# Two groups of four heads write their value products into one output bank of an attention kernel

**Trace summary.** How to read it: one execution, slowest core, us unless ns; L and a number is a source line. 1 busy time by engine, 2 the same in 40 slices (tenths; PEclk the granted TensorE clock), 3 DMA queues, 4 the chain that set the end, 5 groups by cost and what they waited for, 6 DMA issues and landing times.

```text
span 422.1 us, 6259 instructions
## 1 busy us (share of the span) xinstructions
PE 358.8 (85%) x2308; PEld 182.3 (43%) x2308; DVE 225.9 (54%) x708; ACT 215.9 (51%) x447; POOL 22.4 (5%) x42
## 2 busy tenths in 40 slices
PE   4679699978975979999879886998987999899796
PEld 1454355533322444445444323473473343433464
DVE  5676256651408559477775203036177666761651
ACT  3324366578502476466555636618503687676421
POOL 2113000000300003000010001000100100000000
PEclk9788899999988689999998889999996599999689
DMA  7636200000630004300000000000300400000000
GB/s 211 163 96 232 76 2 3 3 2 1 137 88 0 3 8 138 83 3 3 1 3 2 3 0 0 2 0 0 90 23 3 109 8 4 1 3 0 2 25 25
DMA packets 15447, 16.44 MB, mean 39 GB/s; under 512 B 3661, under 2 KB 13810, under 8 KB 15418
## 3 DMA queue, kind: packets, MB, share of 16 engines
q1 hardware_dynamic: 11986, 12.30, 9.8%
q0 software_dynamic: 2208, 3.46, 3.5%
q10 hardware_dynamic: 1224, 0.30, 0.3%
HBM read 4.78 MB, written 0.52 MB: 13 GB/s over the span
## 4 chain that ended last, share of the span: by engine, by line
PE 60%; ACT 14%; DVE 12%; DMA 5%; issue 5%; ACTq 2%; SPq 1%
PE PS L980 10%; PE PS L957 8%; PE PS L923 6%; ACT PR L670 5%; DVE nmax L1274 5%; DMA QA<-nrows 4%; PE PS L1106 4%; PE PS L874 3%; PE PS L1124 3%; PE PS L1102 3%; PE PS L990 3%; PE PS L959 2%; PE PS L1178 2%; PE PS L888 2%; PE PS L878 2%
## 5 line engine op out<-in xcount | busy, mean ns | idle before, releaser
L1274 DVE TENSOR_REDUCE nmax<-PS 128x2 f32<-128x308 f32 (+4 forms) x256 | 113.5, 479 | 82.7 <-PE PS L927 40.8
L670 ACT ACTIVATE PR<-PS 128x512 f32<-128x512 f32 (+3 forms) x256 | 122.2, 516 | 65.5 <-PE PS L961 33.5
L957 PE MATMUL PS<-QA,KS 75*128 75x512 bf16 x192 | 64.4, 340 | 12.7 <-ACT PR L670 6.6
L923 PE MATMUL PS<-KS,QA 72*128 72x154 bf16 (+4 forms) x256 | 65.8, 285 | 10.7 <-DVE nmax L1274 7.4
L923 PEld LDWEIGHTS PS<-KS,QA 72*128 72x128 bf16 x256 | 26.4, 104 | 47.4 <-DVE nmax L1274 25.9
L980 PE MATMUL PS<-PR,V 128*9 128x512 f32 x256 | 35.2, 622 | 0.6 <-ACT PR L670 0.6
L957 PEld LDWEIGHTS PS<-QA,KS 75*128 75x128 bf16 x192 | 19.2, 100 | 33.9 <-ACT PR L670 20.1
L927 PE MATMUL PS<-causal_b,ident_b 128*128 128x128 bf16 x128 | 29.6, 233 | 0.0
L961 PE MATMUL PS<-causal_tb,ident_b 128*128 128x128 bf16 x128 | 28.6, 225 | 0.0
L660 ACT ACTIVATE O<-PS 128x512 f32<-128x512 f32 x24 | 14.3, 595 | 27.5 <-PE PS L980 27.3
L957 PE MATMUL PS<-QA,K 75*128 75x512 bf16 x64 | 26.6, 431 | 1.9 <-ACT PR L670 1.6
(11 more groups left out here) (164 smaller groups left out, 478.4 us busy)
## 6 DMA issues: line engine op xcount, KB each, us to landing
QA<-parts SPq DMA_DIRECT2D x36, 128.0 KB
wl<-in_late SPq DMA_DIRECT2D x4, 665.5 KB, 6.2
QA<-parts POOLq DMA_DIRECT2D x18, 128.0 KB, 4.5
KS<-parts SPq DMA_DIRECT2D x12, 128.0 KB
KS<-parts POOLq DMA_DIRECT2D x6, 128.0 KB, 6.0
cst<-in_consts SPq DMA_DIRECT2D x1, 552.0 KB, 5.4
X<-in_x SPq DMA_DIRECT2D x2, 256.0 KB, 4.6
out_x<-X SPq DMA_DIRECT2D x2, 256.0 KB, 2.3
```

Of the source, the lines that this page charges most:

```text
L670: nc.scalar.activation(PRv[0:rows, N % 2, hh, at:at + S - q0], bank(T_BANKS[tj % 2], rows, S - q0, q0), ACT.Exp).then_inc(probs, 1)
L923: last = mm(bank(bk, P, w, w * i), q, keys, start=True, stop=layer == CROSS1)
L957: last = mm(bank(bk, rows, S - q0, q0), keys, QAv[0:TOP, b, h, q0:S], start=True, stop=layer == CROSS1)
L1274: nc.vector.tensor_reduce(nmax[:, N % 2, at:at + len(ts)], PS[:, S_BANKS[sj % 3], 0:w * len(ts)].rearrange("p (t k) -> p t k", k=w), AX.X, ...
```

**Timings so far.**

| | before |
|---|---|
| time, median of 3 runs | 427.1 us (425.6 to 430.59) |
| the profiled execution | 424.13 us, span 422.1 us, mean granted clock 0.914 |
| PE busy | 358.8 us (85%) |
| DVE (VectorE) busy | 225.9 us (54%) |
| ACT (ScalarE) busy | 215.9 us (51%) |
| chain that ended last, by engine | PE 60%; ACT 14%; DVE 12%; DMA 5%; issue 5% |
| chain, value products L980 | 10% |
| chain, transposes L990 | 3% |

**Computes.**

```python
# q, k, v: [batch, 16 heads, tokens, 8]
att  = einsum('bhsd,bhtd->bhst', q, k) / sqrt(8)     # plus the masks
prob = softmax(att, axis=-1)
out  = einsum('bhst,bhtd->bhsd', prob, v)
out  = out.transpose(0, 2, 1, 3).reshape(2, 512, 128)
```

**Modification.** Two items of one batch form a pair. The odd group goes first, with values of 18 columns (nine zeros, eight values, one), and starts the bank; the even group goes second, with 9 columns, and accumulates onto rows 0 to 8. The copy, the transposes and the reciprocal are issued once per pair, after the second item; the reciprocal has twice the elements, and there are still two multiplications. The value products themselves stay as many, with the same 512-wide moving side. The values are stored as 27 columns per pair of heads, so the copies that fill them are split in two, and zeros are filled as well.

```diff
-OUT_IN = {v_slots(n)[-1] + 1: n for n in T_SLOT}
+OUT_IN = {v_slots(n)[-1] + 1: n // 2 for n in T_SLOT if n % 2}
...
-            return (layer,) + divmod(n, QUADS)
+            b, i = divmod(n, QUADS)
+            return layer, b, QUAD[i]
...
-                    act.wait_ge(pv_mm, E + 1)
+                    act.wait_ge(pv_mm, 2 * E + 2)
...
-                nc.scalar.activation(VS[:, tiles(b), :, 0:HD],
-                                     bank(SIDE[1]).rearrange("p (t h d) -> p t h d", t=TB, h=H), ACT.Copy).then_inc(v_ready, 1)
+                v = bank(SIDE[1]).rearrange("p (t g i h d) -> p (t g) i h d", t=TB, g=PAIRS, i=2, h=4)
+                to = VS[:, tiles(b)].rearrange("p t g h c -> p (t g) h c")
+                for i in range(2):
+                    last = nc.scalar.activation(to[:, :, :, half(i)], v[:, :, i], ACT.Copy)
+                last.then_inc(v_ready, 1)
...
-                    if N >= 1:
-                        pe.wait_ge(o_ready, N)
+                    if N >= 2 and N % 2 == 0:
+                        pe.wait_ge(o_ready, N // 2)
+
+                cols, n = (slice(HD + 1, VW), 2 * HD + 2) if g % 2 else (slice(0, HD + 1), HD + 1)
...
-                    last = mm(PS[32 * head:32 * head + HD + 1, PV_BANK, q0:S], v,
-                              PRv[0:rows, N % 2, head, at:at + S - q0], start=j == 0, stop=j == len(jobs) - 1)
+                    last = mm(PS[32 * head:32 * head + n, PV_BANK, q0:S], v, PRv[0:rows, N % 2, head, at:at + S - q0],
+                              start=g % 2 == 1 and j == 0, stop=g % 2 == 0 and j == len(jobs) - 1)
...
-                r = rden[:, N % 2, :, :]
-                link(nc.vector.reciprocal(r, v[:, :, :, HD]))
-                nc.vector.tensor_tensor(U[:, tiles(b), 4 * HD * g:4 * HD * g + 4 * HD].rearrange("p t (h d) -> p t h d", d=HD),
-                                        v[:, :, :, 0:HD], r.unsqueeze(3).to_broadcast([P, TB, 4, HD]), ALU.mult)\
-                    .then_inc(ao_ready, 1)
+                r = rden[:, N % 2, :, :, :]
+                link(nc.vector.reciprocal(r, v[:, :, :, HD:2 * HD + 2:HD + 1]))
+                for i in range(2):
+                    at = 4 * HD * (g - g % 2 + i)
+                    last = nc.vector.tensor_tensor(U[:, tiles(b), at:at + 4 * HD].rearrange("p t (h d) -> p t h d", d=HD),
+                                                   v[:, :, :, (HD + 1) * i:(HD + 1) * i + HD],
+                                                   r[:, :, :, i].unsqueeze(3).to_broadcast([P, TB, 4, HD]), ALU.mult)
+                last.then_inc(ao_ready, 1)
...
             for b in range(B):
                 for j in range(2):
-                    nc.vector.tensor_copy(V1[:, b, j, :, 0:HD],
-                                          bank(T_BANKS[1], KT, KV * HD, KV * HD * (2 * b + j)).rearrange("p (h d) -> p h d", d=HD))
-                    last = nc.vector.tensor_tensor(V0[:, b, j, :, 0:HD],
-                                                   bank(PV_BANK, KT, D, D * (2 * b + j)).rearrange("p (h d) -> p h d", d=HD), bias, ALU.add)
+                    for i in range(2):
+                        nc.vector.tensor_copy(V1[:, b, j, :, half(i)],
+                                              halves(bank(T_BANKS[1], KT, KV * HD, KV * HD * (2 * b + j)))[:, :, i, 0])
+                        last = nc.vector.tensor_tensor(V0[:, b, j, :, :, half(i)], halves(bank(PV_BANK, KT, D, D * (2 * b + j)))[:, :, i],
+                                                       halves(bv_b[0:KT, :])[:, :, i], ALU.add)
```

More of the change, by code:

```diff
@@ L54 @@
 QUADS = H // 4
+PAIRS = QUADS // 2
+QUAD = (1, 0, 3, 2)
+VW = 3 * (HD + 1)
 ITEMS = B * QUADS
@@ L234, in build @@
         K1 = sb("K1", [P, KV, B * SC], BF16)
-        VS = sb("VS", [P, NT, H, HD + 1])
-        V0 = sb("V0", [KT, B, 2, H, HD + 1])
-        V1 = sb("V1", [KT, B, 2, KV, HD + 1])
+        VS = sb("VS", [P, NT, PAIRS, 4, VW])
+        V0 = sb("V0", [KT, B, 2, PAIRS, 4, VW])
+        V1 = sb("V1", [KT, B, 2, PAIRS, VW])
         PR = sb("PR", [P, 2 * 4 * 1280])
@@ L244, in build @@
         RSTD, VAR2, RMS, LOGV, GSUM, GINV = range(6)
-        rden = sb("rden", [P, 2, TB, 4])
+        rden = sb("rden", [P, 2, TB, 4, 2])
         nmax = sb("nmax", [P, 2, 16])
@@ L369, in place, with half @@
             layer, n = divmod(N, ITEMS)
-            return (layer,) + divmod(n, QUADS)
+            b, i = divmod(n, QUADS)
+            return layer, b, QUAD[i]
+        def half(i):
+            return slice((HD + 1) * 2 * i, (HD + 1) * 2 * i + HD)
         def s_index(N, hh=0, k=0):
@@ L564, in fill @@
                     ins.then_inc(pool_fills, 1)
-            fill(V0[:, :, :, :, HD], 1.0, last=False)
-            fill(V1[:, :, :, :, HD], 1.0)
+            for V_, of in ((V0, ()), (V1, ())):
+                whole = V_[:].rearrange("p b j g h c -> p (b j g h) c") if V_ is V0 else V_[:].rearrange("p b j g c -> p (b j g) c")
+                fill(whole[:, :, HD + 1:2 * HD + 2], 0.0, last=False)
+                fill(whole[:, :, HD:VW:2 * HD + 2], 1.0, last=V_ is V1)
             stack_dmas(pool, SP_K0, (2,))
@@ L576, in _ @@
             pool.wait_ge(pool_fills, fills[0])
-            fill(VS[:, :, :, HD], 1.0)
+            whole = VS[:].rearrange("p t g h c -> p (t g h) c")
+            fill(whole[:, :, HD + 1:2 * HD + 2], 0.0, last=False)
+            fill(whole[:, :, HD:VW:2 * HD + 2], 1.0)
             pool.wait_ge(pool_fills, fills[0])
@@ L899, in s_job @@
                     stream(STREAM_S[N], bk)
-                if g == hh == k == 0:
+                if N % QUADS == hh == k == 0:
                     wait_stacked(pe, q_split(layer, b))
@@ L970, in pass_v @@
                     pe.wait_ge(probs, t_index(N) + T_PER[layer])
-                    if N >= 1:
-                        pe.wait_ge(o_ready, N)
+                    if N >= 2 and N % 2 == 0:
+                        pe.wait_ge(o_ready, N // 2)
+                cols, n = (slice(HD + 1, VW), 2 * HD + 2) if g % 2 else (slice(0, HD + 1), HD + 1)
                 for head in range(4):
                     if layer == SELF:
-                        v = VS[:, TB * b + j, 4 * g + head, :]
+                        v = VS[:, TB * b + j, g // 2, head, cols]
                     elif layer == CROSS0:
-                        v = V0[:, b, j, 4 * g + head, :]
+                        v = V0[:, b, j, g // 2, head, cols]
                     else:
-                        v = V1[:, b, j, g, :]
-                    last = mm(PS[32 * head:32 * head + HD + 1, PV_BANK, q0:S], v,
-                              PRv[0:rows, N % 2, head, at:at + S - q0], start=j == 0, stop=j == len(jobs) - 1)
+                        v = V1[:, b, j, g // 2, cols]
+                    last = mm(PS[32 * head:32 * head + n, PV_BANK, q0:S], v, PRv[0:rows, N % 2, head, at:at + S - q0],
+                              start=g % 2 == 1 and j == 0, stop=g % 2 == 0 and j == len(jobs) - 1)
                 if j == len(jobs) - 1:
@@ L1042, in ffn0_in @@
             def ffn0_in(b):
-                pe.wait_ge(ao_ready, ITEMS + QUADS * (b + 1))
+                pe.wait_ge(ao_ready, ITEMS // 2 + PAIRS * (b + 1))
                 transposes(U, side(0, aoT_ready, b + 1), b, aoT_mm)
@@ L1071, in ffn1_in @@
             def ffn1_in(b):
-                pe.wait_ge(ao_ready, 2 * ITEMS + QUADS * (b + 1))
+                pe.wait_ge(ao_ready, ITEMS + PAIRS * (b + 1))
                 transposes(U, side(0, aoT_ready, B + b + 1), b, aoT_mm)
@@ L1114, in outputs @@
                     if b == 0:
-                        pe.wait_ge(o_ready, 2 * ITEMS)
+                        pe.wait_ge(o_ready, ITEMS)
                 k = TB * b + t
@@ L1143, in shared @@
                     pe.wait_ge(in_tail, 16 * 5)
-                    pe.wait_ge(o_ready, 3 * ITEMS)
+                    pe.wait_ge(o_ready, 3 * ITEMS // 2)
                 else:
@@ L1290, in rows_of_heads @@
             def rows_of_heads(N):
-                _, b, g = place(N)
+                _, b, g = place(2 * N)
                 dve.wait_ge(oT_mm, N + 1)
                 v = PS[:, SIDE[0], :].rearrange("p (t h c) -> p t h c", t=TB, c=32)
-                r = rden[:, N % 2, :, :]
-                link(nc.vector.reciprocal(r, v[:, :, :, HD]))
-                nc.vector.tensor_tensor(U[:, tiles(b), 4 * HD * g:4 * HD * g + 4 * HD].rearrange("p t (h d) -> p t h d", d=HD),
-                                        v[:, :, :, 0:HD], r.unsqueeze(3).to_broadcast([P, TB, 4, HD]), ALU.mult)\
-                    .then_inc(ao_ready, 1)
+                r = rden[:, N % 2, :, :, :]
[6 more added lines that the diff above has]
+                last.then_inc(ao_ready, 1)
             def attention_slot(slot):
@@ L1345, in prep_self @@
                 ts = tiles(b)
-                dve.wait_ge(ao_ready, QUADS * (b + 1))
+                dve.wait_ge(ao_ready, PAIRS * (b + 1))
                 link(nc.vector.tensor_tensor(X[:, ts, :], X[:, ts, :], U[:, ts, :], ALU.add))
```

(13 more changed lines are left out.)

**Predicted.** Waits were taken to run mostly along TensorE in the first and self attentions, alternating between ScalarE's exponentials and TensorE in the last. 8.2 - 1 - 1, about 6 us less, gave 421 us, range 416.5 to 425.5 us.

**Effect.** The edit saved 2.7% of the run time.

The changed kernel took 416.98 us, the median of 4 runs (415.65 to 417.48), beside 427.0 us for the kernel before in the same comparison (425.6 to 430.59): ratio 0.9732, 95% interval 0.9684 to 0.978. The profiled execution took 416.67 us, its span is 414.9 us at a mean granted clock of 0.925 (before 422.1 us at 0.914).

A forecast was written before the change was run, and what follows sets the result against it.

The forecast's parts named there:

- sum of what leaves the chain: Over all three attentions, four pairs at 1.16 us and eight at 0.44 us: at most 8.2 us leave the chain.
- a pair saves 0.44 us of transposes in the first attention, and the same in the self attention: First attention: an item's four transposes take 0.44 us of the chain, the copy runs beside TensorE; the self attention assumed alike.
- a pair saves 1.16 us in the last attention, less 1 us in all: Last attention: copy 0.50 us plus four transposes 0.66 us leave per pair; 1 us comes off for waits on ScalarE's exponentials.
- The term that was mis-sized: Self attention: assumed like the first attention, copy running beside TensorE, so only 0.44 us of transposes leave the chain per pair.
- What was added: Ends of stages some 0.3 us longer, self values' copy split, extra context additions and copies hidden: 1 us for all.
- The range: Whole kernel: 416.5 to 425.5 us; faster by over 1% 0.65, within 1% 0.28, slower by over 1% 0.07.

**Why the prediction had the direction right and the size wrong.**

The forecast was 6 us less; the medians differ by 10 us and the two traces by 7.2. The main cause of the gain, as the traces' 7.2 us show it, is the serial chain of an item's output (copy, transposes, reciprocal, multiplication, hand-off of the bank that the transposes write), which stood on the critical path in few places and cost much there. The stretch from the maxima of the self attention's last item to the first maxima of the last attention fell by 3.76 us (85.23 to 81.47), of which 2.87 us are the wait for the copy, the transposes and the matmuls at 1.2 GHz behind the wait. The two places where a normalisation of the next stage needs the bank that the outputs' transposes use, one in the first attention and one in the last, fell by 1.88 and 1.66 us (11.66 to 9.78 and 8.55 to 6.89). Ordinary pairs gave 0.43 us each in the cross attentions, and that was given back by longer ends and by half-clock stretches elsewhere.

The step of the prediction that failed is its sum of what leaves the chain: it gave each of the twelve pairs the price of an ordinary one, took that for the most there could be (8.2 us), and put at nothing both the copy in the self attention and what waits behind an output for its bank. That 6 us lies near the traces' 7.2 is partly luck: the ordinary pairs brought less than the sum had for them, and three places brought more.

- **The step that a pair saves 0.44 us of transposes in the first attention, and the same in the self attention.** Right for ordinary pairs of the first (0.43 us). In the self attention an ordinary pair saved 0.18 us, since the exponentials then end the waits.
- **The step that a pair saves 1.16 us in the last attention, less 1 us in all.** Too much for an ordinary pair: 6.53 to 6.10 us. Both copy and transposes left the chain, but the exponentials took most of their place.
- **The term that was missing: the bank hand-off.** The sum counted copy and transposes, not what waits for the bank behind the division. At both normalisations the next transposes came 1.96 us after the start of the output's copy before; in the first of them they now come 0.04 us after the rows are scaled. With only these two of the twelve pairs sharing an output both stretches shrank, by 1.86 and 1.65 us, and the kernel took 0.9934 of the time before (0.9893 to 0.9975). With the transposes alone put back into the changed kernel 0.02 and 0.39 us of that returned, with a copy and the wait for it alone 0.26 and 0.42 us: no single operation is the cost, their chain is. Division and hand-off were not put back by themselves.
- **The term that was mis-sized: the end of the self attention.** The prediction had the copy run beside TensorE. At ordinary pairs of the first attention it did; before the last value products of the self attention TensorE idled 0.95 us for it and then fell to 1.2 GHz. From the last exponentials to the end of the last value products it took 8.78 us before and 5.91 us after. The difference is 0.85 us of wait, 1.05 us of transposes, and 0.35 + 0.63 us of matmuls at the lower clock. In all eleven kernels that were profiled, one execution each, the wait and the clock go together. The six in which the last value products wait for the copy (0.94 to 0.98 us idle) fall to 1.2 GHz within 0.6 us of the wait's end, and need 85.23 to 86.29 us for the whole stretch. The five in which they don't wait keep 2.4 GHz until these products end, and need 81.47 to 84.24 us. One of the six is the changed kernel with a copy and the wait for it put back: 86.09 us in its longest execution (428.75 us), though its shortest took 416.81 us, as long as the changed kernel.
- **What is not tied to that wait.** Another 1.18 us of the 3.76 went ahead of the last exponentials, where the kernel before ran 3.5 us at half clock. Three of the five kernels without the wait (only the self pairs, only the last of them, and the transposes put back) run such a half-clock stretch there too and need 83.01 to 84.24 us, so this part is not shown to come from the change.
- **What was added.** The pair's end is 0.18 to 0.33 us longer, as forecast. The new layout without any sharing is at 1.0046 of the time before (0.9994 to 1.0099), which does not tell its cost from nothing.
- **The range left out the clock.** Kernels that differ in a few pairs lay between 417 and 434 us. With only the cross attentions paired the kernel was 1.0134 of the time before (1.0022 to 1.0247) although its pairs saved their time: in its trace it ran the last attention's start at 1.2 GHz, 29.83 us for what takes the changed kernel 19.59 us.

The Trainium skill, "TensorE: Matmul & The Clock Gate", section "A second HAM failure mode: psum-queue depth-cycling", tells of a kernel that cycles through output banks and in which TensorE idles briefly between groups of matmuls, often enough for its clock to swing between its two levels. The traces at the end of the self attention agree as to a short idle time for an output bank: 0.94 to 0.98 us, then 3.25 to 3.5 us at half clock, six times of six. Here it is one such gap and not many.

Open: the traces differ by 7.2 us and the medians by 10, as the kernel before was profiled in an execution of 424.13 us, 2.9 us under its median. The rest may go with the clock. Five of the kernel before that had a mean granted clock of 0.914 to 0.922 took 420.29 to 424.38 us (middle 423.74), the four of the changed kernel, at 0.918 to 0.925, 415.65 to 417.48 us. That puts about 6.8 us on the change at a like clock, an estimate from these executions; whether the better clock comes from the change is not shown. The time with only the self pairs (418.52 us) and with only the cross pairs (433.62 us) don't add up to the whole: by the times alone the self pairs would bring most of the gain, which their stretches in the traces do not bear out. What decides how long the last attention's start stays at half clock is not settled. With 20 dummy matmuls at that place in both, 7.9 us remained between the kernels without and with sharing (430.27 and 422.36 us), so the larger part of the 10 us does not hang on the clock in that stretch.

**What to carry to other kernels.**

Before halving an operation, look for the one place where its whole chain stands in front of something else: here a bank shared between outputs and a normalisation was worth 1.7 to 1.9 us at one pair, and the ordinary pair 0.43 us. Look also for a wait of TensorE of about a microsecond ahead of a dense stretch, since the matmuls behind it may run at half clock. When parts of a change don't add up in time, cut the traces at an instruction that all variants issue alike and compare stretch by stretch with the granted clock beside them.

**What the runs showed of the hardware.**

The granted clock can outweigh the work. With fewer instructions than the kernel before, the kernel with only the cross attentions paired ran 47.75 us in one piece at 1.2 GHz, TensorE busy 44.99 us of them, in an execution of 435.94 us, and its ratio to the kernel before is 1.0134. And a short idle time can stand ahead of a lower clock: in six kernels of six an idle TensorE of 0.94 to 0.98 us at the end of the self attention was followed by a stretch at 1.2 GHz, while the 0.37 us of the other five at the same place was not.
